# Shared expert of two token blocks placed behind the routed experts; block 0's sums loaded table by table; the fourth group's gathers placed between the scatter-adds

### What does this kernel compute?

```
x = x + 0.5 * L0_ffn(layernorm(x), ...)
x = x + L0_attn(layernorm(x), ...)
x = x + 0.5 * L0_ffn(layernorm(x), ...)
x = x + 0.5 * L1_ffn(layernorm(x), ...)
x = x + L1_attn(layernorm(x), ...)
x = x + 0.5 * L1_ffn(layernorm(x), ...)

# inside L0_ffn, x of shape (4096, 256), C = 160, E = 32
Xp = x[slots_token].reshape(E, C, d)
G = einsum('ecd,edi->eci', Xp, W_gate)
U = einsum('ecd,edi->eci', Xp, W_up)
Y = einsum('eci,eid->ecd', silu(G) * U, W_down)
out = zeros.at[slots_token].add(Y * slots_w)
shared = silu(x @ shared_gate.T) * (x @ shared_up.T) @ shared_down.T
return out + shared
```

### What does the change do?

The shared expert's blocks 2 and 3 (`LATE`) are left out of the front part and run after the last routed expert. Their output goes straight into x in on-chip memory and is added in `Combine.dve` by one more add for each half block; their part of the second table is cleared to zero. Groups 2 and 3 of gathers wait for the `up` of 6 blocks where they waited for 8, since the two late blocks have a transposed input of their own; group 3's 10 gathers are issued one at a time between adds 6 to 15. `Combine` loads block 0's parts table by table, each as soon as the adds to that table have landed, inside the expert stage, and sums them in one chain (`dve_first`). The two stores of router weights (`weights`) move ahead of two stores of the shared output.

```diff
+LATE = (2, 3)
+ORDER = tuple(b for b in range(NB) if b not in LATE) + LATE
+NF = NB - len(LATE)
...
+        xT_front = xT_flat[:, 0:KD * NF * BN].rearrange("p (k t) -> p k t", k=KD)
+        xT_late = sc.sb("xT_late", [P, KD, len(LATE) * BN])
...
                 shared(1)
-                clear(1, range(4))
+                clear(cleared[1], range(4))
+                weights(0)
+                weights(1)
                 shared(2)
                 shared(3)
-                weights(0)
-                weights(1)
-                clear(1, range(4, NB))
-                for b in range(4, NB):
-                    shared(b)
+                clear(cleared[1], range(4, NB))
+                clear(other, LATE)
+                for n in range(4, NF):
+                    shared(n)
...
-                for n in range(NP - NADD, NP):
-                    sp.wait_ge(*landed(n))
-                combine.sp(0)
+                for n in range(NTAB):
+                    ends = finished(E - NTAB + n) if n == NTAB - 1 else (CAP * (E - NTAB + n + 1) - 1) // P + 1
+                    for piece in range(ends - (NADD if n == 0 else 1), ends):
+                        sp.wait_ge(*landed(piece))
+                    combine.sp_first(n)
...
-                pool.wait_ge(gu_made, 2 * NB)
+                pool.wait_ge(gu_made, 2 * NF)
                 index.pool(2, range(SA), xg[2], table, gathered)
-                index.pool(3, range(SA), xg[3], table, gathered)
...
                 for n in range(NP):
                     add(n)
+                    if 6 <= n < 6 + SA:
+                        index.pool(3, range(n - 6, n - 5), xg[3], table, gathered)
...
@@ TensorE, front part @@
+                down(4, 1)
                 number_slots(2)
-                down(4, 1)
-                up(6, 0)
                 down(5, 0)
-                up(6, 1)
+                down(5, 1)
                 number_slots(3)
-                down(5, 1)
-                up(7, 0)
-                down(6, 0)
-                up(7, 1)
-                down(6, 1)
-                down(7, 0)
                 turn_rows(0)
-                down(7, 1)
                 spread(0)
...
@@ TensorE, behind the experts @@
+                late_ps = (ps_a, ps_b[:, 0:2])
+                late_y = (ps_y, ps_d.rearrange("p (t d) -> p t d", d=D))
+                pe.wait_ge(slots_ready, NM)
+                pe.wait_ge(index.tokens_ready, NM)
+                for n in range(NF, NB):
+                    for m in range(2):
+                        up(n, m, late_ps[m])
+                    for half in range(2):
+                        down(n, half, late_y[half])
...
@@ ScalarE @@
+                def keep_late(n, half, ps):
+                    act.wait_ge(y_made, 2 * n + half + 1)
+                    at = ORDER[n] * BT + half * (BT // 2)
+                    s.activation(x[:, at:at + BT // 2, :], ps, ACT.Copy).then_inc(y_kept, 1)
...
@@ VectorE @@
+                dve.wait_ge(piece_made, NP)
+                for n in range(NF, NB):
+                    for m in range(2):
+                        hidden(n, m, (ps_a, ps_b[:, 0:2])[m])
...
@@ Combine @@
+    def sp_first(self, n):
+
+        for half in range(2):
+            at = half * (BN // 2)
+            part = self.sums[n * TAB + at:n * TAB + at + BN // 2].rearrange("(t q) d -> q t d", q=P)
+            self.nc.sync.dma_start(self.parts[:, half, n], part).then_inc(self.first_landed[n], 16)
...
+    def dve_first(self):
...
+        v.tensor_tensor(parts[:, :, 0], parts[:, :, 0], parts[:, :, 1], ALU.add).then_inc(self.first_step, 1)
...
+        v.tensor_tensor(parts[:, :, 0], parts[:, :, 0], parts[:, :, 2], ALU.add).then_inc(self.first_step, 1)
...
+            v.tensor_tensor(rows, parts[:, half, 0], parts[:, half, 3], ALU.add).then_inc(self.added, 2)
...
+        if isinstance(b, int) and b in LATE:
+            count = 2 * LATE.index(b) + half + 1
+            v.tensor_tensor(rows, parts[:, half, 0], rows, ALU.add).then_inc(self.late_step, 1)
+            v.wait_ge(self.late_step, count)
+            v.tensor_tensor(rows, parts[:, half, 1], rows, ALU.add).then_inc(self.added, 1)
```

More of the change, by code:

```diff
@@ L418, in moe @@
         index = Index(nc, sc, con, a_of, b_of, spare)
-        xT = sc.sb("xT", [P, KD, T])
+        LENT_XT = 2 * SA * ROW + NY * D
+        xT_flat = sc.sb("xT", [P, LENT_XT])
+        xT_front = xT_flat[:, 0:KD * NF * BN].rearrange("p (k t) -> p k t", k=KD)
+        xT_late = sc.sb("xT_late", [P, KD, len(LATE) * BN])
         early = sc.sb("early", [P, NB * BT * D])
-        ln = Norm(sc, nc, x, con, BT, ps_a, whole_xT=xT, xn=early.rearrange("p (b t d) -> p b t d", b=NB, d=D))
-        xT_flat = xT.rearrange("p k t -> p (k t)")
+        ln = Norm(sc, nc, x, con, BT, ps_a, whole_xT=xT_front, xn=early.rearrange("p (b t d) -> p b t d", b=NB, d=D))
         GT = KD * 2 * ME * CAP
@@ L506, in moe, with xT_of @@
         base, other, *cleared = (sums[n * TAB:n * TAB + T].rearrange("(t q) d -> q t d", q=P) for n in range(NTAB))
+        def xT_of(b):
+            n = ORDER.index(b)
+            return (xT_front[:, :, n * BN:(n + 1) * BN] if n < NF
+                    else xT_late[:, :, (n - NF) * BN:(n - NF + 1) * BN])
         def finished(e):
@@ L547, in weights, with clear, shared @@
                     sp.dma_start(by_tile[:, r * RT:(r + 1) * RT, D:ROW], score[:, r]).then_inc(weight_stored, 16)
-                def clear(n, blocks):
+                def clear(where, blocks):
                     for b in blocks:
-                        sp.dma_start(cleared[n][:, b * BT:(b + 1) * BT], zero.unsqueeze(1).to_broadcast([P, BT, D]))\
+                        sp.dma_start(where[:, b * BT:(b + 1) * BT], zero.unsqueeze(1).to_broadcast([P, BT, D]))\
                             .then_inc(zero_stored, 16)
-                def shared(b):
-                    sp.wait_ge(y_kept, 2 * b + 2)
-                    sp.dma_start(other[:, b * BT:(b + 1) * BT], shared_y[:, b % 2]).then_inc(y_stored[b % 2], 16)
+                def shared(n):
+                    b = ORDER[n]
+                    sp.wait_ge(y_kept, 2 * n + 2)
+                    sp.dma_start(other[:, b * BT:(b + 1) * BT], shared_y[:, n % 2]).then_inc(y_stored[n % 2], 16)
                 def load(i):
@@ L576, in _ @@
                 sp.wait_ge(zero_set, 1)
-                clear(0, range(4))
+                clear(cleared[0], range(4))
                 rows(4)
@@ L588, in _ @@
                 start_sums(7)
-                clear(0, range(4, NB))
+                clear(cleared[0], range(4, NB))
                 sp.wait_ge(x_stored[1], 16 * (NB - 2))
@@ L653, in _ @@
                 pool.wait_ge(x_stored[0], 32)
-                pool.wait_ge(zero_stored, 16 * NB * (NTAB - 2))
+                pool.wait_ge(zero_stored, 16 * (NB * (NTAB - 2) + len(LATE)))
                 for p in range(2):
-                    pool.wait_ge(y_stored[p], 16 * NB // 2)
+                    pool.wait_ge(y_stored[p], 16 * NF // 2)
                 for n in range(NP):
                     add(n)
+                    if 6 <= n < 6 + SA:
+                        index.pool(3, range(n - 6, n - 5), xg[3], table, gathered)
             @block.tensor
@@ L677, in router @@
                     for t in range(BT):
-                        at = b * BN + t * P
                         for k in range(KD):
-                            ins = mm(ps_r[:, part * BT + t, :], xT[:, k, at:at + P], wr[:, k, :],
+                            ins = mm(ps_r[:, part * BT + t, :], xT_of(b)[:, k, t * P:(t + 1) * P], wr[:, k, :],
                                      start=k == 0, stop=k == KD - 1)
@@ L697, in count, with up, down @@
                     ins.then_inc(counted, 1)
-                def up(b, m):
-                    after(pe, h_made, 2 * (b - 1) + m + 1)
-                    for n, wt in enumerate((wg, wu)):
+                def up(n, m, ps=None):
+                    after(pe, h_made, 2 * (n - 1) + m + 1)
+                    for j, wt in enumerate((wg, wu)):
                         for k in range(KD):
-                            ins = mm(ps_gu[:, m, n, :], wt[:, k, m * P:(m + 1) * P], xT[:, k, b * BN:(b + 1) * BN],
-                                     start=k == 0, stop=k == KD - 1)
+                            ins = mm(ps_gu[:, m, j, :] if ps is None else ps[:, j, :], wt[:, k, m * P:(m + 1) * P],
+                                     xT_of(ORDER[n])[:, k, :], start=k == 0, stop=k == KD - 1)
                     ins.then_inc(gu_made, 1)
[L707 to L711, removed]
+                def down(n, half, ps=ps_y):
+                    pe.wait_ge(h_made, 2 * n + 2)
+                    after(pe, y_kept, 2 * n + half)
+                    for i in range(BT // 2):
+                        t = half * (BT // 2) + i
                         for m in range(2):
-                            ins = mm(ps_y[:, n, :], h[:, b % 2, m, t * P:(t + 1) * P], wd[:, m, :],
```

(104 more changed lines are left out.)

### What does the profiler show before the change?

One profiled execution on the slowest core, in us unless ns is written; L12 is line 12 of the kernel. 1 busy time (PEld: TensorE's weight loads), 2 busy tenths in 40 slices (PEclk: granted clock), 3 DMA queues, 4 the chain that ended last, 5 costly groups with the idle time before them and its releaser, 6 DMA issues. The chain is left out here.

```text
span 1214.4 us, 17166 instructions
## 1 busy us (share of the span) xinstructions
PE 1040.0 (86%) x5110; PEld 617.6 (51%) x5128; DVE 719.0 (59%) x2523; ACT 559.1 (46%) x1071; POOL 375.4 (31%) x448
## 2 busy tenths in 40 slices
PE   7999769958999899989996689946888599995997
PEld 4755446634665466656663556612334356551343
DVE  5596123316885466665793132227887599963785
ACT  6611113323666645549311123326666555524884
POOL 4005465650110222223006556631110256522110
PEclk9999879988999799999899789977889799997998
DMA  9968647785550001009659448777420000000012
GB/s 326 319 221 175 117 119 183 172 171 181 161 157 0 10 1 52 0 27 313 234 146 167 129 105 208 166 167 231 147 83 1 0 1 1 0 1 0 19 52 70
DMA packets 119783, 140.72 MB, mean 116 GB/s; under 512 B 17776, under 2 KB 114400, under 8 KB 117600
## 3 DMA queue, kind: packets, MB, share of 16 engines
q1 hardware_dynamic: 104352, 117.58, 29.7%
q0 software_dynamic: 15360, 22.29, 12.4%
HBM read 82.17 MB, written 58.72 MB: 116 GB/s over the span
## 5 line engine op out<-in xcount | busy, mean ns | idle before, releaser
L637 POOL DMA_INDIRECT ffn_sums<-ffn0b_xT,ffn0b_into x40 | 62.5, 1562 | 35.6 <-ACT ffn0b_xT L917 23.6
L637 POOL DMA_INDIRECT ffn_sums<-ffn0a_xT,ffn0a_into x40 | 62.5, 1562 | 35.2 <-ACT ffn0a_xT L917 24.6
L1060 DVE TENSOR_TENSOR ffn0b_h<-ffn0b_sg,ffn0b_ps_b 128x160 f32<-128x160 f32 x32 | 10.3, 321 | 70.7 <-ACT ffn0b_sg L907 51.6
L1060 DVE TENSOR_TENSOR ffn0a_h<-ffn0a_sg,ffn0a_ps_b 128x160 f32<-128x160 f32 x32 | 10.3, 322 | 70.4 <-ACT ffn0a_sg L907 52.6
L1185 DVE TENSOR_TENSOR main_spare<-main_spare 128x1024 f32<-128x1024 f32 x32 | 39.0, 1219 | 20.4 <-DMA main_spare<-ffn_sums 20.3
L782 PE MATMUL ffn0a_ps_b<-main_x,ffn0a_h 128*32 128x256 f32 (+2 forms) x144 | 44.9, 414 | 7.0 <-DVE ffn0a_h L1060 4.1
L782 PE MATMUL ffn0b_ps_b<-main_x,ffn0b_h 128*32 128x256 f32 (+2 forms) x144 | 45.8, 421 | 5.9 <-ACT ffn0b_xT L917 3.6
L2470 PE MATMUL attn_ps_k<-attn_xk,mixing_wk 128*128 128x512 f32 (+1 forms) x96 | 46.1, 603 | 0.0
L2475 PE MATMUL attn_ps_r<-attn_xr,mixing_wr 128*128 128x512 f32 (+1 forms) x96 | 45.2, 593 | 0.7 <-DVE attn_out L2339 0.7
L1601 POOL TENSOR_TENSOR attn_attend_state_m<-attn_attend_state,attn_attend_heads 128x512 f32<-128x512 f32 x15 | 19.1, 1273 | 86.1 <-DVE attn_attend_state L1642 80.6
L760 PE MATMUL ffn0b_ps_b<-ffn0b_early,main_x 128*128 128x160 f32 x256 | 45.1, 324 | 0.0
(11 more groups left out here) (470 smaller groups left out, 2698.9 us busy)
## 6 DMA issues: line engine op xcount, KB each, us to landing
main_spare<-ffn_sums SPq DMA_DIRECT2D x128, 256.0 KB, 3.8
main_x<-w_experts SPq DMA_DIRECT2D x16, 1536.0 KB, 7.1
ffn_sums<-main_x SPq DMA_DIRECT2D x32, 512.0 KB, 7.5
ffn_sums<-ffn0a_zero SPq DMA_DIRECT2D x16, 512.0 KB
ffn_sums<-ffn0b_zero SPq DMA_DIRECT2D x16, 512.0 KB
ffn_rows<-ffn0a_early SPq DMA_DIRECT2D x8, 512.0 KB, 8.4
ffn_rows<-ffn0b_early SPq DMA_DIRECT2D x8, 512.0 KB, 5.2
x_out<-main_x SPq DMA_DIRECT2D x8, 512.0 KB, 2.9
```

Of the source, the lines that this page charges most:

```text
L637: g.indirect_dma_start(out=sums[:, :], out_offset=IndirectOffsetOnAxis(ap=into[:, at, j:j + 1], axis=0), in_=ys[:, n % NY, :], in_offset=N ...
L1060: v.tensor_tensor(eh[:, p, :], esg[:, p, :], ps_b[:, p, CAP:2 * CAP], ALU.mult).then_inc(eh_made, 1)
```

### How long did it take before?

| | us |
|---|---|
| median of 3 runs (lowest, highest) | 1216.86 (1213.6, 1217.04) |
| profiled execution: own time | 1216.6 |
| profiled execution: span in the trace | 1214.4 |
| TensorE matmul busy, share of the span | 1040.0, 86% |
| VectorE busy, share | 719.0, 59% |
| ScalarE busy, share | 559.1, 46% |
| GpSimd busy, share | 375.4, 31% |
| 40 adds of ffn0a, first and last start | 170.5, 262.3 |
| 40 adds of ffn0b, first and last start | 706.7, 799.0 |
| loads of `Combine` (`main_spare<-ffn_sums`) x128, first start | 266.6 |
| TensorE busy in 150 to 180, of 30 | 17.95, granted clock 0.77 |
| TensorE busy in 210 to 240, of 30 | 28.60, granted clock 1.00 |
| TensorE busy in 270 to 300, of 30 | 24.19, granted clock 0.77 |

### What happened to the run time?

Change in run time: -2.4%.

The changed kernel takes 1191.02 us (median of 10 runs, 1186.11 to 1197.0) against 1220.18 us for the kernel before (10 runs, 1213.6 to 1226.01). The ratio is 0.9758, 95% interval 0.9731 to 0.9786: 29 us faster. Ratios are taken from executions made next to each other, so they can differ by a few tenths of a per cent from the quotient of two medians shown. All executions counted here are fast ones, but for two of the ten with the early stores alone (1217.04 and 1219.8 us), which were slow as whole executions sometimes are and don't count in its ratio.

A forecast was written before the change was run, and what follows sets the result against it. Bound: GpSimd's gathers, experts with adds, last adds' landing; TensorE paces the middle. Per stage 24.5 - 26 + 9 = 7.5 us, plus 2 and 2.5, less 2: 10 us, 20 to 22 for both, hence 1194 us, range 1173 to 1213.

The forecast's parts named there:

- the first add near 146 us: Each expert stage's front: no 11.5 us wait and no 13.0 us of gathers ahead, so the first add comes 24.5 us earlier.
- The per-stage gain: Each of the two expert stages, with the start of the next, was to gain 10 us, 20 to 22 us for both.
- block 0's loads: Start of the next stage: block 0's parts are already landed, worth 2 us.
- the third group's wait for the last `up`: Front of each expert stage: GpSimd's 11.5 us stand goes, as group 2 follows group 1 at once with six blocks.
- the ten gathers: Front of each expert stage: ten gathers, 1.30 us apart, no longer stand ahead of the adds, worth 13.0 us.
- The late blocks' place: End of each expert stage: the two shared-expert blocks come back behind the experts and cost 26 us.
- TensorE's idle time: End of each expert stage: of 12.97 us idle about 4 us remain, so 9 of the late blocks' 26 us are free.
- The way to a gain twice as large: Experts: if GpSimd and not TensorE limits them after the early start, TensorE gets ahead; time near 1175 us.
- a better clock: Start of the next stage: TensorE enters without the long pause, at a clock nearer full, worth 2.5 us.
- the extra adds: The late blocks' extra adds, four of 0.7 us, cost about 2 us a stage.
- The slower way: Stalls beside the gathers let the experts' start move only 10 us, 26 us added behind: about 1225 us; slower by over 0.3%: 0.08.

### Why was the prediction right in its time and wrong in its cause?

**The main cause.** The kernel became 29 us faster (1220.2 to 1191.0 us), and two small reorderings carry it. Placing the fourth group's ten gathers between the adds, alone in the kernel before, took off 16 us (ratio 0.9856). Moving the two stores of router weights ahead of two stores of the shared output, alone, took off about 11 us (ratio 0.991). With both, and all of the shared expert still in front, the kernel took 1192.6 us, ratio 0.9774; the whole change has 0.9758. The difference, the share of the shared expert's move and by far the largest edit, is 0.2%, and zero lies within the intervals.

**The time.** 1194 us was forecast and 1191.0 measured, and the first add near 146 us was measured at 144.7. The per-stage gain was forecast as 10 us and came out as 12.4 and 14.6 us. That the first add fits is luck. Since the third group started 17.5 us earlier (122.94 for 140.47) and ten gathers no longer stood ahead of the adds, GpSimd was free 30.3 us earlier. But it then waited for the experts' first output, 8.80 us instead of 4.30, and that left 25.8. The forecast lacked both: what the early stores gave, and that the experts' own start took over as the limit. With block 0's loads alone put back, the third group started another 2.9 us earlier and the first add stayed where it was, at 144.7.

**The step that failed: what frees the front.** The prediction put 11.5 us of the earlier first add down to the third group's wait for the last `up`, ended by the late blocks, and 13.0 us to the ten gathers, and priced the order of the stores at nothing. But the first gather waits in the program for the stored weights: it started at 90.16 us instead of 101.96 with the stores moved. With only the stores put back into the changed kernel, the first gather was at 103.55 us, the first add at 152.48 instead of 144.71, and the time 1206.5 us. So the third group's early start needs both parts, and 11 us (the stores alone) to 15 us (the stores alone put back) at the kernel's end hang on a term that the sum did not have.

**The late blocks' place.** In the front they do cost time, and more than the 11.5 us forecast: with all blocks in front and the three other parts kept, the first add was at 159.0 us, 14.3 us later than with two of them behind. At the end they cost 27.1 us (26 forecast), of which TensorE's idle time paid 12.0 us (9 forecast). But the kernel with all blocks in front and the three other parts kept is the one to compare with, and its moved gathers left TensorE idle for 20.2 us at the end of ffn0a. Against it the late blocks let the experts end 14.1 us earlier and put 27.1 us behind them: 14.1 - 27.1 + 20.2 = 7.1 us in ffn0a. In ffn0b 1.8 us were left, in the profiled spans 5.5 us, and in the medians under 2 us. Beside the early stores alone, and beside the moved gathers alone, the late blocks gave no gain at all (0.9917 for 0.991, and 0.9883 for 0.9856). They turn a wait ahead of the experts into work behind them.

**The gathers' place.** Counted as 13.0 us a stage, the cost of ten gathers ahead of the adds. Put back in the changed kernel, with nothing else, it cost 15 us by the medians and 19 by the ratios; alone in the kernel before, the new place gave 16 and 17: 8 to 9 us a stage. The mechanism is right and its size was taken too large. Alone in the kernel before, it brought the first add forward by 9.0 us, since the third group started 1.8 us later and the wait for the experts' first output grew from 4.30 to 6.60 us; the longer stretch of the adds took 2.4 us of that back, and the attention began 6.6 us earlier. That GpSimd has room for them among the adds is shown by the stretch of the adds, which took 95 us for 93 with ten more DMAs in it. The way to a gain twice as large, near 1175 us, wanted GpSimd and not TensorE as the experts' limit; in those 95 us TensorE was busy for 89.29 and GpSimd for 72.40.

**The start of the next stage.** Forecast were 2 us for block 0's loads, 2.5 us for a better clock and 2 us lost to the extra adds. With the loads put back after all adds the kernel took 1190.6 us (ratio 0.9764), so loading by table is worth nothing beside the late blocks: the next stage had no wait for its first sum either way. The granted clock did rise, from 0.79 to 0.89 of full speed over the attention's first 30 us, and TensorE was busy for 1.5 us less in the whole attention, but the time does not show it: the attention took 1.4 us more, from 269.8 to 271.2 us between TensorE's first work in it and in ffn0b, and the rest behind ffn0b took 0.5 us less. What the extra adds cost isn't shown: with them the attention took 271.2 us in the changed kernel, but 268.7 with the stores alone put back. These terms together were forecast at plus 2.5 us a stage.

**The slower way.** The prediction's case for 1225 us, an experts' start that moves by only 10 us with all the late work behind it, did not come: the first add moved by 25.8 us. What it warned of is real in a milder form. With the gathers back ahead of the adds and two blocks late, the first add still moved by 18.2 us, but the attention began just 3.0 us earlier than in the kernel before (268.05 for 271.02), and the kernel gained under 1%.

### What carries over to other kernels?

Before moving a large piece of work, look at what an idle queue is really waiting for at the start of a stage: here a store that stood behind two others held twenty gathers by 12 us. Work that only the last group needs can go into the gaps of a queue that another engine paces, where it costs little (2 us for ten gathers here); but look at the end of the stretch, where that queue then finishes later than the engine that paced it. When one wait is taken away, the next one takes over: 30 us won on GpSimd's queue moved the first add by 26. Moving work from before a stage to behind it pays only as much as there is idle time behind it, and the difference must be measured against the change's small parts, one by one, before it gets the credit.

### What did the runs show of the hardware?

Compute engines stopped for many microseconds at a time while gathers were under way, with "remote" as releaser: ScalarE for 11.02 us in the kernel before and 12.50 in the one after. The waits in ffn0a from 88 to 180 us, the kernel before (columns: who waited for whom, us in total, times, longest):

```profile
ACT main_x L892 <- remote: 23.3, 4, 11.0
ACT ffn0a_sg L907 <- remote: 14.7, 2, 7.9
...
ACT ffn0a_sg L884 <- remote: 4.0, 2, 2.3
...
DVE ffn0a_found L362 <- remote: 1.2, 1, 1.2
```

and the kernel after:

```profile
ACT main_x L918 <- remote: 17.1, 2, 12.5
DVE ffn0a_found L365 <- remote: 15.5, 3, 10.8
...
ACT ffn0a_early L926 <- remote: 7.2, 1, 7.2
...
DVE ffn0a_early L1088 <- remote: 2.7, 1, 2.7
...
ACT ffn0a_sg L904 <- remote: 0.9, 1, 0.9
```

ScalarE's sum to 42.0 us before and 25.2 us after, VectorE's to 1.2 and 18.2 us: together 43 us in both kernels.

The longest stood in ffn0b of the changed kernel with the stores alone put back (waits from 600 to 715 us), and TensorE waited 17.45 us behind it:

```profile
ACT ffn0b_early L926 <- remote: 26.4, 1, 26.4
```

It ended at 674.3 us, 3.5 us after the row of the third group's last gather. In no run was there such a stop among adds with gathers between them; where all gathers stood ahead of the adds in the changed kernel, one of 2.5 us ended 2.7 us behind the first add.

In the kernel after, ScalarE's 12.50 us lie between 108.2 and 120.7 us. The DMA view (queue and kind: packets, MB, share of 16 engines) has just two packets of instruction queues there, one from 108 to 114 us:

```profile
q0 software_dynamic: 165, 0.52, 65.5%
q1 hardware_dynamic: 811, 0.81, 38.0%
q8 instruction: 1, 0.02, 1.1%
```

and one from 114 to 118 us:

```profile
q0 software_dynamic: 110, 0.35, 85.7%
q1 hardware_dynamic: 160, 0.16, 11.0%
q14 instruction: 1, 0.01, 0.5%
```

This fits engines that wait for their next instructions behind the gathers' packets, but no run separated it from another cause, and it stays open.

An indirect DMA's row on GpSimd is not its transfer: the row ended at 119.5 us and the rows of the first group were usable at 129.8 us. The Trainium skill, Perfetto Trace Analysis, section "DMA Instruction — SWDGE (GPSIMD)", says that such a row ends when the descriptors have been generated and not when the data have moved; the trace agrees, with those 10 us between the two.
